# Low-pass block on eight cores: one scratch tensor with rows of 192 channels in place of two with 128 and 64

## The chip, the cores and the metric

The kernel runs on the eight cores of one Trainium2 chip. Each core works on two of the sixteen images and nothing is exchanged between cores. The metric is the device time of the slowest core, in microseconds. The time before is 302.09 us, the median of two runs (299.87 and 304.31).

## What is computed

For x of shape (16 images, 64 rows, 64 columns, 768 channels), float32:

```python
xs = einsum('bhwc,dc->bhwd', x, W1) + b1     # 768 -> 192 channels
xs = gelu(xs, approximate=False)
# per image and channel: 2-D FFT, keep the middle quarter of the frequencies,
# inverse FFT, real part, absolute value
xs = fft_low(xs)
xs = einsum('bhwd,cd->bhwc', xs, W2) + b2    # 192 -> 768 channels
return x + xs
```

The low pass is linear and separable but for a small term: it is a 64 x 64 matrix along the columns (w), another along the rows (h), and a correction by a few sums, which the kernel calls the corner. The 192 channels are treated as 128 "main" and 64 "rest" channels.

## The kernel before, in words

**Tiles and pairs.** An image has 32 tiles of 128 tokens; two tiles make a pair, so there are 16 pairs per image and 32 in all. Four tiles make a group, 8 per image. x lies in ten slots of one group each; the results are added into the same slots and stored from there, and a slot is loaded again when its group has been stored.

**Step A, per pair.** ScalarE (L450) and VectorE (L571) split x into a high and a low part. TensorE multiplies by W1 (L335, L336). VectorE adds the parts (L582, L586), ScalarE computes GELU twice (L457, L458), VectorE the low part (L592). TensorE filters the pair along w (`filter_w_pair`, L348 to L350). ScalarE copies the result from PSUM to one of three slots of the tile `filt` (`stage_filtered`, L464) and issues the writes to DRAM (`write_rows`, L469). ScalarE may copy into a slot only when the writes of the pair three before have landed (L463), and everything behind that copy in ScalarE's program waits with it.

**The turn through DRAM.** The filter along h needs another layout: positions of h on the partitions. The scratch tensors `rows` (main) and `rows_rest` (rest) have one place per tile of the pair (t), pair, partition p and channel. Partition p holds 32 columns of one of four (row, half of the columns) combinations, so a read of 32 successive p gives one partition of the tile `cols` (main, 32 x 128 values) or `cols_rest` (rest, 32 x 64 values). SP, which also issues all loads of x and all stores, reads the scratch in chunks of pairs (`read_cols`, L249 to L260). A chunk of four pairs lands on 32 partitions, every second one from each of two transfers per tensor. The chunks are pairs 0 to 3, 4 to 7, 8 to 11, 12 to 14, and 15 alone (L42); SP waits until the pairs of a chunk have landed in DRAM before it issues the reads.

**Step Y, per image.** TensorE filters along h: twelve banks of four columns each, 4 for the rest channels first and then 8 for the main channels (`y_bank`, L362 to L375). Ahead of the first bank it waits for all chunks (L364 to L366). VectorE adds the corner (L608) and ScalarE takes the absolute value (L476).

**Step B, per group.** Six units, one for each 128 of the 768 output channels: y is split into high and low parts (L487, L500, L617, L625), TensorE multiplies by W2 (L392, L393, L400, L401, L408), VectorE adds b2 and x (L637), and SP stores.

**The order** is written out by hand (`ORDER`, L55 to L61). The first image's pairs run first. Its last row is written in step A 17; then steps A 18 and A 19, which belong to the second image, stand ahead of the first Y. Steps A 20 to A 31 run among the groups B 0 to B 5 of the first image. After A 31 come two units of B 6, the last filter along w ("F"), ten units of B 6 and B 7 but for two of the latter, and the second Y. The first two chunks of the first image are read in the middle of the loads of x (L289), the others when all loads in hand are issued (L291); those of the second image behind the last reload (L299 to L301).

Of the kernel before, what the change touches and what calls it, by code (L numbers as in the profile page):

```python
# [18 lines left out]
F32 = mybir.dt.float32  # L19
# [4 lines left out]
P = 128  # L24
CORES = 8
BATCH, H, W, C, D = 16, 64, 64, 768, 192
IMAGES = BATCH // CORES
KC = C // P
DR = D - P
# [5 lines left out]
ALL_PAIRS, ALL_GROUPS = IMAGES * PAIRS, IMAGES * GROUPS  # L35

WTOP, WW = 2, W // 2
RW = 2 * WTOP
MAIN_BANKS = WW // 4
REST_BANKS = WW // 8  # L40
Y_BANKS = MAIN_BANKS + REST_BANKS
CHUNKS = ((0, 4), (4, 8), (8, 12), (12, 15), (15, 16))  # L42
FILT_SLOTS = 3

CORNER = 4 * 4 * WTOP
# [57 lines left out]
def lowpass_kernel(nc, xt, w1t, b1, w2t, b2, filter_w, filter_h, filter_corner, out):  # L103

    rows = nc.dram_tensor("rows", (2, ALL_PAIRS, P, P), F32, kind="Internal").ap()
    rows_rest = nc.dram_tensor("rows_rest", (2, ALL_PAIRS, P, DR), F32, kind="Internal").ap()

    ctx = ExitStack()
    with ctx:  # L110
        def sb(name, shape, dt=F32):
            return ctx.enter_context(nc.sbuf_tensor(name, shape, dt))

        def sem(name):
            return ctx.enter_context(nc.semaphore(name))
# [17 lines left out]
        filt = sb("filt", [P, FILT_SLOTS, 2, D])  # L133
# [6 lines left out]
        cols = sb("cols", [P, WW, P])  # L140
        cols_rest = sb("cols_rest", [P, WW // 2, 2 * DR])
# [39 lines left out]
        s_fs = sem("filtered_staged")  # L181
        s_fw = [sem(f"rows_written{n}") for n in range(FILT_SLOTS)]
        s_cols = [sem(f"cols_loaded{c}") for c in range(len(CHUNKS))]
        s_diff = sem("corner_diff")
        s_acc = sem("corner_acc_done")
        s_cmm = sem("corner_sums_done")
# [15 lines left out]
        def x_tile(t):  # L202

            return x[:, t // GTILES % X_SLOTS, t % GTILES, :, :]
# [18 lines left out]
        def y_parts_before(b):  # L223
            return b + 2 * -(-b // GROUPS)

        @block.sync
        def _(sp):
            def load(a):
                g, pair = divmod(a, 2)
                tiles = slice(2 * pair, 2 * (pair + 1))  # L230
                sp.dma_start(x[:, g % X_SLOTS, tiles, :, :].rearrange("p t k n -> p (t k n)"),
                             xt[g, :, tiles, :, :].rearrange("p t k n -> p (t k n)")).then_inc(s_x[a % (2 * X_SLOTS)], 16)

            def store(b, first, end):
                sp.wait_ge(s_add, KC * b + end)
                s = b % X_SLOTS
                sp.dma_start(out[b, :, :, first:end, :].rearrange("p t k n -> p t (k n)"),
                             x[:, s, :, first:end, :].rearrange("p t k n -> p t (k n)")).then_inc(s_out[s], 16)

            def store_group(b):  # L240
                store(b, 0, HALF)
                store(b, HALF, KC)

            def reload(g):
                sp.wait_ge(s_out[g % X_SLOTS], 2 * 16)
                load(2 * g)
                load(2 * g + 1)

            def read_cols(i, c):  # L249
                first, end = (PAIRS * i + q for q in CHUNKS[c])  # L250
                for n in range(FILT_SLOTS):
                    sp.wait_ge(s_fw[n], 2 * 16 * len(range(n, end, FILT_SLOTS)))
                if c == 0 and i > 0:
                    sp.wait_ge(s_ylo, y_parts_before(GROUPS * i))
                    sp.wait_ge(s_yrest, 2 * GROUPS * i)
                places = 2 * WTOP
                for t in range(2):
                    for part, source in ((cols, rows), (cols_rest, rows_rest)):
                        sp.dma_start(part[2 * places * CHUNKS[c][0] + t:2 * places * CHUNKS[c][1]:2, :, :].rearrange("p w d -> p (w d)"),  # L259
                                     source[t, first:end, :, :].rearrange("q (n w) d -> (q n) (w d)", w=WW)).then_inc(s_cols[c], 16)  # L260

            for n in range(2):
                k = slice(HALF * n, HALF * (n + 1))
                sp.dma_start(w1f[:, k, :], w1t[:, k, :]).then_inc(s_w1[n], 16)
                sp.dma_start(x_tile(0)[:, k, :].rearrange("p k n -> p (k n)"), xt[0, :, 0, k, :].rearrange("p k n -> p (k n)")).then_inc(s_x0[n], 16)
            for t in range(1, 3):
                sp.dma_start(x_tile(t).rearrange("p k n -> p (k n)"), xt[0, :, t, :, :].rearrange("p k n -> p (k n)")).then_inc(s_x0[t + 1], 16)
            sp.dma_start(b1_rows[:], b1).then_inc(s_b1, 16)
            sp.dma_start(fwf, filter_w).then_inc(s_fwf, 16)
            sp.dma_start(x_tile(3).rearrange("p k n -> p (k n)"), xt[0, :, 3, :, :].rearrange("p k n -> p (k n)")).then_inc(s_x0[4], 16)  # L270
            load(2)
            for a in range(3, 2 * X_SLOTS):
                if a > X_AHEAD:
                    sp.wait_ge(s_m1, 2 * (a - X_AHEAD))
                if a == 2 * (X_SLOTS - 2):
                    sp.wait_ge(s_w1lo, 2)
                    sp.wait_ge(s_fwlo, 1)
                if a == 2 * (X_SLOTS - 1):
                    sp.wait_ge(s_w2lo, KC)
                load(a)  # L280
                if a == W2_AFTER:
                    sp.dma_start(w2f[:, 0, :], w2t[0:P, :]).then_inc(s_const, 16)
                    for n in range(2):
                        sp.dma_start(w2f[DR * n:DR * (n + 1), 1, :], w2t[P:D, :]).then_inc(s_const, 16)
                if a == W2_AFTER + 1:
                    sp.dma_start(fh[:], filter_h).then_inc(s_const, 16)
                    sp.dma_start(fc[:], filter_corner).then_inc(s_const, 16)
                    sp.dma_start(b2_cols[:], b2).then_inc(s_const, 16)
                if a in COLS_AFTER:  # L289
                    read_cols(0, COLS_AFTER[a])  # L290
            for c in range(len(COLS_AFTER), len(CHUNKS)):  # L291
                read_cols(0, c)
            store_group(0)
            for b in range(1, ALL_GROUPS - X_SLOTS):
                store(b, 0, HALF)
                reload(X_SLOTS + b - 1)
                store(b, HALF, KC)
            reload(ALL_GROUPS - 1)
            for c in range(len(CHUNKS) - 1):  # L299
                read_cols(1, c)  # L300
            read_cols(1, len(CHUNKS) - 1)  # L301
            store(6, 0, HALF)
            store(6, HALF, KC)
            for b in range(7, ALL_GROUPS - 1):
                store_group(b)
            for k in range(KC):
                store(ALL_GROUPS - 1, k, k + 1)
            for s in range(X_SLOTS):
                stores = sum(KC if b == ALL_GROUPS - 1 else 2 for b in range(s, ALL_GROUPS, X_SLOTS))
                sp.wait_ge(s_out[s], 16 * stores)  # L310

        @block.tensor
        def _(pe):
# [48 lines left out]
            def y_bank(i, n):  # L362

                if n == 0:  # L364
                    for chunk in s_cols:
                        pe.wait_ge(chunk, 4 * 16 * (i + 1))  # L366
                if n >= O_BANKS:
                    pe.wait_ge(s_yev, Y_BANKS * i + n - O_BANKS + 1)
                elif i >= 1:
                    pe.wait_ge(s_add, UNITS_BEFORE_Y - O_BANKS + n + 1)  # L370
                hidden, _ = y_bank_of(n)
                o = ps_o[(n + Y_FIRST) % O_BANKS]
                for j in range(4):
                    ins = nc.tensor.matmul(o[:, j * P:(j + 1) * P], hidden[:, j, :], fh[:], start=True, stop=True)  # L374
                ins.then_inc(s_y, 1)  # L375
# [62 lines left out]
        def _(act):  # L438
# [21 lines left out]
            def stage_filtered(a):  # L460
                act.wait_ge(s_f, a + 1)
                if a >= FILT_SLOTS:
                    act.wait_ge(s_fw[a % FILT_SLOTS], 2 * 16 * (a // FILT_SLOTS))  # L463
                nc.scalar.activation(filt[:, a % FILT_SLOTS, :, :].rearrange("p t d -> p (t d)"), ps_f[a % 2][:, 0:2 * D], ACT.Copy).then_inc(s_fs, 1)  # L464

            def write_rows(a):
                act.wait_ge(s_fs, a + 1)
                for part, channels in ((rows, slice(0, P)), (rows_rest, slice(P, D))):
                    act.dma_start(part[:, a, :, :].rearrange("t p d -> p t d"), filt[:, a % FILT_SLOTS, :, channels]).then_inc(s_fw[a % FILT_SLOTS], 16)  # L469

            def make_absolute(i, n):
                act.wait_ge(s_yev, Y_BANKS * i + n + 1)
# [48 lines left out]
            for step, n, *blocks in ORDER:  # L521
                if step == "A":
# [14 lines left out]
                    if W2_IN <= n < W2_IN + KC:  # L537
                        c = slice((n - W2_IN) * P, (n - W2_IN + 1) * P)
# [9 lines left out]
                elif step == "Y":  # L548
                    first, second, last = y_parts(GROUPS * n)
# [220 lines left out]
```

## Time and profile before

| | |
|---|---|
| median of two runs | 302.09 us |
| profiled execution | 302.25 us |
| span of its slowest core (core 1) | 300.4 us |
| spans of the eight cores | 287.9 to 300.4 us |
| TensorE busy | 276.8 us (92%) |
| VectorE busy | 231.7 us (77%) |
| ScalarE busy | 133.9 us (45%) |
| DMA packets | 43,814 with 64.86 MB; under 512 B 11,280 |
| SP's queue (q1) | 26,384 packets, 58.29 MB, 64.0% of 16 engines' span |
| ScalarE's queue (q10) | 17,408 packets, 6.30 MB, 8.6% |

The profile is of one execution. The span is the time from the first to the last instruction of a core; the profiled execution's time is a little longer. PE is TensorE, DVE VectorE, ACT ScalarE; SPq and ACTq are the DMA issues on SP's and ScalarE's queues. A busy share says nothing of which engine set the end: the waits and their places do. The clock that TensorE was granted is given as a share of full speed.

### The profile page before, as it was taken

Reading aid. Unit: us, or ns where it says so; the run is one execution under the profiler, and the core shown is the slowest. Engines: PE = TensorE matmul, PEld = TensorE weight load, DVE = VectorE, ACT = ScalarE, POOL = GpSimd, SP = SyncE. Lnnn points to the kernel's source line nnn. Section 1 sums busy time; section 2 is a strip of 40 time slices with the busy share of each in tenths; the row PEclk is TensorE's granted clock in tenths of the full one; section 3 lists DMA queues with packets and bytes.
Section 4 is the critical chain, followed back from the end, with each engine's and each line's share of the span. In section 5 each row is a group of like instructions: output and inputs, shape, how many; then the busy total and the mean of one; then the engine's idle time right before and its main releaser. Section 6 shows DMA issues by size and latency. Waiting matters only on the chain.

```text
span 300.4 us, 4432 instructions; the slowest of 8 cores (287.9 to 300.4 us)
## 1 busy us (share of the span) xinstructions
PE 276.8 (92%) x1562; PEld 248.3 (83%) x1562; DVE 231.7 (77%) x409; ACT 133.9 (45%) x250; POOL 56.1 (19%) x74
## 2 busy tenths in 40 slices
PE   7789999979996599999999999997969999999994
PEld 5679999969995597788979899996849988888883
DVE  2689999969975177988897979993555897888873
ACT  3567667667673066116274546654004822211100
POOL 0014335747523000000041111543100000000000
PEclk9999999999999599999999999998997999999999
DMA  7999999996686000579799999798645046666668
GB/s 159 301 310 286 268 303 206 323 306 203 176 220 146 15 0 0 210 188 330 243 304 333 308 257 323 208 234 182 155 140 212 0 164 234 233 218 238 234 230 236
DMA packets 43814, 64.86 MB, mean 216 GB/s; under 512 B 11280, under 2 KB 38544, under 8 KB 43280
## 3 DMA queue, kind: packets, MB, share of 16 engines
q1 hardware_dynamic: 26384, 58.29, 64.0%
q10 hardware_dynamic: 17408, 6.30, 8.6%
q8 instruction: 12, 0.20, 0.3%
q14 instruction: 10, 0.08, 0.1%
HBM read 33.12 MB, written 31.46 MB: 215 GB/s over the span
## 4 chain that ended last, share of the span: by engine, by line
PE 48%; DMA 29%; DVE 8%; SPq 4%; ACT 4%; issue 3%; ACTq 1%; POOL 1%; DVEq 0%
DMA rows_rest<-filt 13%; PE ps_o L374 8%; DMA x<-xt_dram 7%; PE ps_h L335 7%; DMA out_dram<-x 6%; PE ps_o L392 5%; PE ps_o L400 5%; PE ps_o L393 5%; PE ps_o L401 5%; PE ps_o L408 5%; PE ps_h L336 3%; DMA cols_rest<-rows_rest 3%; DVE xlo L571 2%; ACT xhi L450 2%; SPq L259 2%
## 5 line engine op out<-in xcount | busy, mean ns | idle before, releaser
L335 PE MATMUL ps_h<-w1s,xhi 128*128 128x384 f32 x384 | 111.7, 358 | 2.4 <-DVE xlo L645 2.1
L336 PE MATMUL ps_h<-w1s,xlo 128*128 128x192 f32 x384 | 96.1, 250 | 0.0
L637 DVE SCALAR_TENSOR_TENSOR x<-ps_o,b_cols,x 128x512 f32<-128x512 f32 x96 | 69.2, 746 | 19.1 <-PE ps_o L408 18.9
L335 PEld LDWEIGHTS ps_h<-w1s,xhi 128*128 128x128 f32 x384 | 72.2, 188 | 4.2 <-issue 3.7
L336 PEld LDWEIGHTS ps_h<-w1s,xlo 128*128 128x128 f32 x384 | 73.3, 191 | 0.2
L571 DVE TENSOR_TENSOR xlo<-x,xhi 128x768 fp32r<-128x768 f32 (+1 forms) x65 | 63.4, 978 | 7.5 <-ACT xhi L450 7.5
L450 ACT ACTIVATE xhi<-x 128x768 fp32r<-128x768 f32 (+1 forms) x65 | 52.3, 814 | 22.3 <-DMA x<-xt_dram 16.4
L699 POOL TENSOR_TENSOR diff<-hid 128x192 f32<-128x192 f32 x30 | 22.1, 736 | 130.3 <-ACT hid L458 130.3
L392 PE MATMUL ps_o<-y_rest,w_hi 128*128 128x512 f32 x96 | 38.8, 405 | 0.3 <-DVE x L637 0.3
L393 PE MATMUL ps_o<-y_rest,w_lo 128*128 128x512 f32 x96 | 38.4, 400 | 0.0
L400 PE MATMUL ps_o<-y_hi,w_hi 128*128 128x512 f32 x96 | 38.4, 400 | 0.0
L401 PE MATMUL ps_o<-y_hi,w_lo 128*128 128x512 f32 x96 | 38.3, 399 | 0.0
L408 PE MATMUL ps_o<-y_lo,w_hi 128*128 128x512 f32 x96 | 38.0, 399 | 0.0
L487 ACT ACTIVATE y_rest<-cols_rest 64x256 fp32r<-64x256 f32 x32 | 13.3, 414 | 49.1 <-PE ps_o L408 48.9
L457 ACT ACTIVATE hid_hi<-hid 128x384 fp32r<-128x384 f32 x32 | 16.8, 525 | 32.6 <-DVE hid L586 30.5
L582 DVE TENSOR_TENSOR hid<-ps_h,b_rows 128x192 f32<-128x192 f32 x64 | 22.5, 351 | 7.1 <-PE ps_h L336 6.7
L592 DVE TENSOR_TENSOR hid_lo<-hid,hid_hi 128x384 fp32r<-128x384 f32 x32 | 22.3, 697 | 4.0 <-ACT hid L458 3.9
L701 POOL TENSOR_TENSOR corner_acc<-corner_acc,diff 128x192 f32<-128x192 f32 x30 | 24.5, 816 | 2.4
L586 DVE TENSOR_TENSOR hid<-ps_h,hid 128x192 f32<-128x192 f32 x64 | 22.6, 353 | 1.2
L392 PEld LDWEIGHTS ps_o<-y_rest,w_hi 128*128 128x128 f32 x96 | 18.4, 191 | 5.0 <-DVE x L637 0.8
L400 PEld LDWEIGHTS ps_o<-y_hi,w_hi 128*128 128x128 f32 x96 | 18.3, 191 | 4.7 <-ACT y_hi L500 0.3
L408 PEld LDWEIGHTS ps_o<-y_lo,w_hi 128*128 128x128 f32 x96 | 18.2, 190 | 4.5
(46 smaller groups left out, 274.2 us busy)
## 6 DMA issues: line engine op xcount, KB each, us to landing
x<-xt_dram SPq DMA_DIRECT2D x30, 768.0 KB, 8.1
out_dram<-x SPq DMA_DIRECT2D x30, 768.0 KB, 5.0
rows<-filt ACTq DMA_DIRECT2D x32, 128.0 KB, 5.4
cols<-rows SPq DMA_DIRECT2D x12, 256.0 KB, 9.1
rows_rest<-filt ACTq DMA_DIRECT2D x32, 64.0 KB, 7.2
cols_rest<-rows_rest SPq DMA_DIRECT2D x12, 128.0 KB, 9.2
out_dram<-x SPq DMA_DIRECT2D x6, 256.0 KB, 3.0
x<-xt_dram SPq DMA_DIRECT2D x3, 384.0 KB, 7.6
```

Of the source, the lines that this page charges most:

```text
L335: nc.tensor.matmul(h[:, 0:2 * D], hi, w1s[:, k, :], start=k == 0, stop=False)
L336: ins = nc.tensor.matmul(h[:, D:2 * D], lo, w1s[:, k, 0:D], start=False, stop=k == KC - 1)
L374: ins = nc.tensor.matmul(o[:, j * P:(j + 1) * P], hidden[:, j, :], fh[:], start=True, stop=True)
L392: nc.tensor.matmul(o[:], w2_hi[:, 1, c], both, start=True, stop=False)
L393: nc.tensor.matmul(o[:], w2_lo[:, 1, c], both, start=False, stop=False)
L400: nc.tensor.matmul(o[:], w2_hi[:, 0, c], hi, start=False, stop=False)
L401: nc.tensor.matmul(o[:], w2_lo[:, 0, c], hi, start=False, stop=False)
L408: nc.tensor.matmul(o[:], w2_hi[:, 0, c], lo, start=False, stop=True).then_inc(s_o, 1)
L450: nc.scalar.activation(xhi[:, t % X_TILES, k, :], x_tile(t)[:, k, :], ACT.Copy).then_inc(s_xhi, 1)
L571: nc.vector.tensor_tensor(xlo[:, t % X_TILES, k, :], x_tile(t)[:, k, :], xhi[:, t % X_TILES, k, :].bitcast(F32), ALU.subtract).then_inc(s_ ...
L637: nc.vector.scalar_tensor_tensor(x_unit, ps_o[u % O_BANKS][:].rearrange("p (t n) -> p t n", t=GTILES), b2_cols[:, k:k + 1], x_unit, ALU.ad ...
L701: nc.gpsimd.tensor_tensor(corner_acc[:, 0:D], corner_acc[:, 0:D], diff[:], ALU.add).then_inc(s_acc, 1)
```

## The change

The two scratch tensors become one with 192 channels per place, so a pair is written with one transfer, in runs of 768 bytes (two per partition). The reads take 128 or 64 of the 192 channels of each place, so they consist of runs of 512 or 256 bytes. The last two chunks become one of four pairs. In each chunk the rest channels are read first and have semaphores of their own; the first bank of Y waits for these, and the first main bank for the main channels.

```diff
-CHUNKS = ((0, 4), (4, 8), (8, 12), (12, 15), (15, 16))
+CHUNKS = ((0, 4), (4, 8), (8, 12), (12, 16))
...
-    rows = nc.dram_tensor("rows", (2, ALL_PAIRS, P, P), F32, kind="Internal").ap()
-    rows_rest = nc.dram_tensor("rows_rest", (2, ALL_PAIRS, P, DR), F32, kind="Internal").ap()
+    rows = nc.dram_tensor("rows", (2, ALL_PAIRS, P, D), F32, kind="Internal").ap()
...
+        s_cols_rest = [sem(f"cols_rest_loaded{c}") for c in range(len(CHUNKS))]
...
                 for n in range(FILT_SLOTS):
-                    sp.wait_ge(s_fw[n], 2 * 16 * len(range(n, end, FILT_SLOTS)))
+                    sp.wait_ge(s_fw[n], 16 * len(range(n, end, FILT_SLOTS)))
...
-                for t in range(2):
-                    for part, source in ((cols, rows), (cols_rest, rows_rest)):
-                        sp.dma_start(part[2 * places * CHUNKS[c][0] + t:2 * places * CHUNKS[c][1]:2, :, :].rearrange("p w d -> p (w d)"),
-                                     source[t, first:end, :, :].rearrange("q (n w) d -> (q n) (w d)", w=WW)).then_inc(s_cols[c], 16)
+                for part, channels, landed in ((cols_rest.rearrange("p w (v d) -> p (w v) d", v=2), slice(P, D), s_cols_rest[c]), (cols, slice(0, P), s_cols[c])):
+                    for t in range(2):
+                        sp.dma_start(part[2 * places * CHUNKS[c][0] + t:2 * places * CHUNKS[c][1]:2, :, :],
+                                     rows[t, first:end, :, channels].rearrange("q (n w) d -> (q n) w d", w=WW)).then_inc(landed, 16)
...
                 if n == 0:
+                    for chunk in s_cols_rest:
+                        pe.wait_ge(chunk, 2 * 16 * (i + 1))
+                if n == REST_BANKS:
                     for chunk in s_cols:
-                        pe.wait_ge(chunk, 4 * 16 * (i + 1))
+                        pe.wait_ge(chunk, 2 * 16 * (i + 1))
...
                 if a >= FILT_SLOTS:
-                    act.wait_ge(s_fw[a % FILT_SLOTS], 2 * 16 * (a // FILT_SLOTS))
+                    act.wait_ge(s_fw[a % FILT_SLOTS], 16 * (a // FILT_SLOTS))
...
-                for part, channels in ((rows, slice(0, P)), (rows_rest, slice(P, D))):
-                    act.dma_start(part[:, a, :, :].rearrange("t p d -> p t d"), filt[:, a % FILT_SLOTS, :, channels]).then_inc(s_fw[a % FILT_SLOTS], 16)
+                act.dma_start(rows[:, a, :, :].rearrange("t p d -> p t d"), filt[:, a % FILT_SLOTS, :, :]).then_inc(s_fw[a % FILT_SLOTS], 16)
```

## Rows read from the trace of the kernel before

**Rows 1.** Spans of cores (us) and mean granted TensorE clock.
```profile
core 1: 300.4 us, clock 0.977
...
core 6: 291.5 us, clock 0.987
core 7: 287.9 us, clock 0.993
```

**Rows 2.** Waits: total us, times, longest; cores 1, 6 and 7 in turn.
```profile
PE ps_o L374 <- DMA cols_rest<-rows_rest: 8.4, 2, 5.7
...
PE ps_o L374 <- DMA cols_rest<-rows_rest: 7.5, 2, 6.0
...
PE ps_o L374 <- DMA cols_rest<-rows_rest: 4.0, 2, 2.4
```

**Rows 3.** Core 1 by stretches: length, busy per engine, clock, DMA share, GB/s.
```profile
101.00:114.10 13.10, 13.05 (x96) 12.94 (x97) 8.29 (x13) 6.93 (x13) 0.00 (x0) 0.83 0.01 1
...
207.60:222.60 15.00, 14.96 (x60) 12.06 (x60) 8.57 (x16) 1.81 (x4) 2.82 (x5) 0.89 0.53 125
...
225.30:237.70 12.40, 12.40 (x97) 12.40 (x98) 8.29 (x13) 6.95 (x13) 0.00 (x0) 0.87 0.36 129
```

**Rows 4.** The two Y stages of core 7 by stretches.
```profile
95.30:106.30 11.00, 10.98 (x97) 10.86 (x97) 8.29 (x13) 7.01 (x13) 0.89 (x2) 1.00 0.01 2
212.80:225.20 12.40, 12.36 (x97) 12.39 (x98) 8.29 (x13) 6.97 (x13) 0.00 (x0) 0.88 0.32 118
```

**Rows 5.** Core 1 in order of time at the first Y: start, length, instruction.
```profile
86.12 0.87 ACTq L469 DMA_DIRECT2D rows_rest<-filt  x1
...
90.34 0.83 SPq L259 DMA_DIRECT2D cols<-rows  x1
...
95.38 0.56 SPq L259 DMA_DIRECT2D cols_rest<-rows_rest  x1
...
101.05 3.33 PE L374 MATMUL ps_o<-fh,cols_rest 128*128 128x128 f32 x14 [5.75 <-DMA cols_rest<-rows_rest]
```

**Rows 6.** Core 1 in order of time at the second Y.
```profile
213.79 0.49 ACTq L469 DMA_DIRECT2D rows_rest<-filt  x1
...
219.33 0.59 SPq L259 DMA_DIRECT2D cols<-rows  x1
...
225.29 1.62 PE L374 MATMUL ps_o<-fh,cols_rest 128*128 128x128 f32 x6 [2.65 <-DMA cols_rest<-rows_rest]
```

**Rows 7.** Core 1 in order of time where ScalarE waits for a slot.
```profile
65.00 0.45 PE L348 MATMUL ps_f<-hid_hi,fw_hi 128*128 128x384 f32 x1 [2.08 <-DVE hid_lo L592]
...
189.72 1.00 ACTq L469 DMA_DIRECT2D rows_rest<-filt  x1
...
204.55 0.49 ACT L464 ACTIVATE filt<-ps_f 128x384 f32<-128x384 f32 x1 [3.93 <-DMA rows_rest<-filt]
...
207.64 0.47 PE L348 MATMUL ps_f<-hid_hi,fw_hi 128*128 128x384 f32 x1 [2.01 <-DVE hid_lo L592]
```

**Rows 8.** DMA between 86.5 and 90: packets, MB, share; landing us.
```profile
q10 hardware_dynamic: 1442, 0.50, 60.0%
...
rows_rest<-filt ACTq DMA_DIRECT2D x1, 64.0 KB, 4.7
```

**Rows 9.** DMA between 295 and 299.5, the last stores.
```profile
q1 hardware_dynamic: 2278, 1.13, 87.2%
```

**Rows 10.** DMA issues, KB and median landing; for rows_rest smallest, median, largest.
```profile
cols_rest<-rows_rest SPq DMA_DIRECT2D x12, 128.0 KB, 9.2
out_dram<-x SPq DMA_DIRECT2D x6, 256.0 KB, 3.0
...
DMA to landing us min/median/max: 1.8/7.4/14.7
```

**Rows 11.** DMA between 207 and 209.5: packets, MB, share; landing us.
```profile
q1 hardware_dynamic: 71, 0.49, 99.0%
...
cols<-rows SPq DMA_DIRECT2D x1, 256.0 KB, 4.6
```

## The prediction

> **What bounds it now.** I read the list of cores first, because the time is that of the slowest: core 1 needs 300.4 us, core 6 291.5 and core 7 287.9 [rows 1]. The profiled execution took 302.25 us, 1.85 more than core 1's span; the median of the two runs shown is 302.09, so a sum made against this execution needs no other correction.
>
> Then the waits on TensorE, on three cores [rows 2]. The two Y stages (the row filter, line 374) wait for the read of the rest channels: 8.4 us on core 1, 7.5 on core 6, 4.0 on core 7. TensorE has nothing else to do there, since all later work needs y. Third, the table by stretches [rows 3, 4]: behind such a wait the granted clock falls to its lower level, 1.2 instead of 2.4 GHz, for a part of the stage. A Y stage at the full clock took 11.00 us on core 7; with a part at the lower one it took 13.10 and 12.40 on core 1 and 12.40 on core 7. So each wait costs up to 2.1 us more than its length.
>
> Fourth, the order of events at the stages of core 1. In Y0, pair 15's second write is issued at 86.12, the first of eight reads of the last two chunks goes out at 90.34 and the last at 95.38, and TensorE, done with its tiles at 95.30, starts at 101.05 [rows 5]. In Y1 the last write is issued at 213.79, the reads follow at 219.33, and TensorE waits 2.65 us [rows 6].
>
> Fifth, a loss that is no part of Y. A slot of the staging tile is free again only when its two writes have landed. The write issued at 189.72 held ScalarE until 204.55, 3.93 us of it idle; TensorE lost 2.01 us to that at 207.64 and ran the next stretch of 15.00 us at a mean clock of 0.89 (1.65 us). The same had cost 2.08 us at 65.00 [rows 3, 7].
>
> **What all of it is worth.** Core 1: 5.75 + 2.1 in Y0, 2.65 + 1.4 in Y1, 2.08 + 2.01 + 1.65 from the held slots, together 17.6, which leaves 282.8. Core 6: 7.5, and some 1.4 of clock as core 7 shows it once, leaves 282.6. Core 7: 4.0 + 1.4 leaves 282.5. Three cores so far apart now end alike: these waits make nearly all of the difference between cores, and 282.7 is the floor below which TensorE's own work allows nothing.
>
> **The write.** Per pair, 256 runs of 512 bytes and 256 of 256 become 256 runs of 768, in one issue on ScalarE's queue instead of two (the issue that goes ran beside other work, and I count nothing for it). A window that holds almost only writes shows 1442 packets that filled 60% of 16 engines for 3.5 us, 23.3 ns each [rows 8]; 512-byte runs alone, in the last stores, took 27.6 ns (87.2% of 16 engines for 4.5 us, 2278 packets) [rows 9]. By these two lengths a longer run costs little more than a short one: about 36 ns for 768 bytes, 256 of them in place of 512 at 23.3, some 0.17 us of all 16 engines saved per pair. That is small. What matters is how long a write lands: from 1.8 us to 14.7 [rows 10]. The long ones are those beside loads and reads, so I take it that packets of the two queues take turns, and that half the packets need half the turns. The bounds: unchanged (14.75 us for the one issued at 189.72), or down to the 1.8 of an undisturbed one. I take half, 7.4: it lands at 197.1, before ScalarE asks for the slot at 200.6. Both held slots go: 5.7 us on core 1.
>
> **The read.** A chunk of four pairs was 64 large packets, each of 8 or 16 KB on one partition; now it is 2048 runs, 1024 of 256 bytes and 1024 of 512, or 64 and 64 for each DMA engine. The issue stays one instruction, 0.56 to 0.83 us on SP [rows 5, 6]: stores of 512 runs are issued and land in 3.0 us [rows 10], of which 32 x 27.6 ns = 0.9 are runs and 2.1 are fixed. No row shows a read in such short runs beside other traffic. From below: 64 x 27.6 ns = 1.8 us for the rest and as much for the main channels. From above: the median landing of the present reads, 9.2 us [rows 10], most of which is queueing behind other transfers. A present read in a quiet stretch landed in 4.6 us, and such reads moved 0.49 MB in 2.5 us at 99% busy [rows 11], which would give the 524 KB of the main channels 2.7. The ends at the Y stages are quiet in that way, so I take 2.1 + 1.8 for the rest, and 2.1 + 2.7 for the main part behind it.
>
> **Y0 on core 1.** With no faster write at all, pair 15 lands 4.7 us after 86.12 [rows 8], at 90.8. SP now issues four reads and not eight: rest at 90.8 and 91.4, main at 92.0 and 92.6. The rest lands at 91.4 + 3.9 = 95.3, just when TensorE is done; the main part at 92.6 + 4.8 = 97.4, while the four rest banks, at the full clock a third of the 11.00 us, keep TensorE until 99.0. So the late 12-to-16 chunk, which now holds four pairs behind the last write where it held one, is covered by the rest banks; were they not there, it would cost 2.1. With the faster write there are 1 to 2 us to spare. The wait of 5.75 and the low clock behind it go.
>
> **Y1 on core 1.** The last write landed 5.5 us after its issue beside the reads of chunk 12 to 15. Those reads are gone; between 1.8 and 5.5 I take 3.5. Reads then start at 213.8 + 3.5 = 217.3, the rest lands at 217.9 + 3.9 = 221.8, before TensorE is done with its units at 225.29 - 2.65 = 222.6. At 5.5 it would be 223.8, a wait of 1.2. The wait of 2.65 and the clock behind it go.
>
> **Edits at nothing.** The four added waits on TensorE for the main chunks and the extra semaphores are passed when everything has landed; cover gone, the price is the 2.1 above. SP's wait on the last pair before the whole chunk holds back only stores of groups whose units are not made yet.
>
> The sum on core 1 is all 17.6, on the two others 8.9 and 5.4, and the slowest ends at 282.8 + 1.85 = 284.6. Some of eight cores will keep a late write or a short wait; I leave one of the 1.65 to 2 us kind: **286 us**. Likeliest alone: 283 to 290.
>
> The Trainium skill, "DMA: Bandwidth & Descriptors", section "Specifications", says that below 512 bytes a DMA engine does a read-modify-write, which speaks against the 256-byte reads. Rows 8, where half of the packets have 256 bytes, show a lower mean than that of the 512-byte runs, so for writes to DRAM the trace does not agree. Were each such run as dear as two, the rest would land 1.8 us later: by that the estimate would be 289.
>
> **Rivals.**
> (a) Writes land no faster, because the turns and not the packets set it. For it: the longest landings stand beside loads. Then the held slots stay (5.7), and 1.2 of wait with its 1.4 of clock stays in Y1: 302.25 - 17.6 + 5.7 + 2.6 = **293**. 0.17.
> (b) The short runs land like the present reads, 9.2 us after issue: the rest at 100.6 in Y0 (0.4 gained) and 227.1 in Y1 (1.8 lost); only the held slots are won besides: 302.25 - 5.7 - 0.4 + 1.8 = **298**. Against it: the 4.6 us in a quiet stretch. This is also the case in which the change doesn't do what it says. 0.12.
> (c) **Slower.** A run read from DRAM into one partition costs far more than a stored one, as all 128 of an engine's runs go to a single partition, one after another. With X ns for a run, the main part lands 2.1 us and 128 X after the last issue, at 94.7 + 128 X in Y0 and 221.2 + 128 X in Y1. Eight of the twelve banks are main ones, two thirds of 11.00 us, so before the change they began 7.3 us ahead of the ends of the stages at 114.1 and 237.7 [rows 3], at 106.8 and 230.4. That is reached at X = 95 and 72 ns, on the mean 83, three times the 27.6 measured. The held slots won give 5.7 more, 22 ns; from about 105 ns a run the kernel is slower, each further ns costing 2 x 0.128 us. At 150 ns it is 302.25 + 0.256 x 45 = **314**. Against it: nothing in the rows makes a run of this length cost even 30 ns. 0.11.
>
> **Numbers.** Forecast 0.60, (a) 0.17, (b) 0.12, (c) 0.11. Two per cent, about what a measurement of this kernel can tell from no change (its two runs are 1.5% apart), is 296.05 at one end and 308.1 at the other: faster 0.77 (forecast and a), same 0.12, slower 0.11. The range, 283 to 298, holds the forecast, (a) and about half of (b).
>
> **What would show it.** Right: TensorE's waits at line 374 for the rest channels under 1 us per stage and both Y stages near 11 us; no ScalarE wait for the staging tile above 1 us; writes landing in a median under 5; spans of the cores within 4 us of each other near 283 to 286; packets up by 7,680 (16,384 runs read for 512 large ones, 8,192 runs written for 16,384). Wrong: a wait of TensorE for the main chunks in the middle of Y, which means X well above 28 ns (c); the rest landing 9 us after issue (b); ScalarE still held at the staging tile (a). The forecast also fails if the time won at Y comes back later, as a wait for x where the second image is reloaded behind the first stores.

## The result and the profile after

The changed kernel takes 288.18 us against 301.45 for the kernel before in the same series (medians). Three of the change's eleven executions were slow, 304 to 317 us, with cores of one die at a lower clock, and the ratios and the differences of medians from here on leave such executions out. The ratio is 0.9538 with a 95% interval of 0.9494 to 0.9582, and the median of the change is 286.8 us. The forecast was 286 us, a ratio of 0.947 to the 302.09 shown. The profiled execution took 285.6 us.

The page of the changed kernel: its span, the busy time of the engines, the granted clock in 40 slices, and the chain that ended last, by engine; then that chain before the change.

```profile
span 283.8 us, 4393 instructions; the slowest of 8 cores (279.4 to 283.8 us)
...
PE 272.4 (96%) x1562; PEld 246.3 (87%) x1562; DVE 231.0 (81%) x409; ACT 133.7 (47%) x250; POOL 55.5 (20%) x74
...
PEclk9897999999999999999999999999999999999999
...
PE 88%; DMA 4%; DVE 4%; SPq 2%; issue 1%; ACT 0%; DVEq 0%
```
```profile
PE 48%; DMA 29%; DVE 8%; SPq 4%; ACT 4%; issue 3%; ACTq 1%; POOL 1%; DVEq 0%
```

The chain is TensorE's own work for 88% of the span, with 4% of DMA; before it was 48% and 29%. Each is the chain of the slowest core, 5 now and 1 before. On core 5 the clock falls only in the second and the fourth slice, at the start of the kernel, and not behind the two Y stages. The cores answer to [rows 1]:

```profile
core 1: 279.8 us, clock 1.000
...
core 5: 283.8 us, clock 0.988
core 6: 279.6 us, clock 0.999
core 7: 283.0 us, clock 0.998
```

Core 1 loses 20.6 us, core 6 11.9, core 7 4.9. Next, the waits for the reads at Y, which answer to [rows 2], on cores 0 and 1, and the wait of ScalarE for the staging tile on core 7 (total us, times, longest):

```profile
PE ps_o L377 <- DMA cols_rest<-rows: 1.7, 1, 1.7
...
PE ps_o L377 <- DMA cols_rest<-rows: 0.2, 1, 0.2
...
ACT filt L467 <- DMA rows<-filt: 3.7, 2, 2.8
```

Core 0 has the longest Y wait that is left; cores 2, 4, 5 and 6 have none, and all that are left are in the first Y. Core 7 has the only large slot wait. The Y stages of core 1 by stretches (length, busy time of TensorE, weight loads, VectorE, ScalarE, GpSimd, clock, DMA share, GB/s):

```profile
91.25:102.20 10.95, 10.92 (x96) 10.81 (x97) 8.39 (x14) 7.88 (x15) 1.18 (x2) 1.00 0.19 36
206.15:217.10 10.95, 10.95 (x98) 10.91 (x98) 9.04 (x14) 6.99 (x13) 0.00 (x0) 1.00 0.49 184
```

Both Y stages run at the full clock in 10.95 us, where [rows 3] had 13.10 and 12.40. Next, core 6 in the late part of step A, before and after: the first matmul of the same two filters along w, and before the change ScalarE's copy behind a held slot.

```profile
59.53 0.36 PE L348 MATMUL ps_f<-hid_hi,fw_hi 128*128 128x384 f32 x1
...
60.92 0.49 ACT L464 ACTIVATE filt<-ps_f 128x384 f32<-128x384 f32 x1 [1.70 <-DMA rows_rest<-filt]
...
93.15 0.36 PE L348 MATMUL ps_f<-hid_hi,fw_hi 128*128 128x384 f32 x1
```
```profile
58.64 0.36 PE L348 MATMUL ps_f<-hid_hi,fw_hi 128*128 128x384 f32 x1
...
90.64 0.36 PE L348 MATMUL ps_f<-hid_hi,fw_hi 128*128 128x384 f32 x1
```

The same eight pairs take core 6 32.00 us where they took 33.62.

Core 1 at the first Y in order of time, to be held against [rows 5]: start, length, instruction.

```profile
81.52 0.37 ACTq L471 DMA_DIRECT2D rows<-filt  x1
...
85.92 1.19 SPq L259 DMA_DIRECT2D cols_rest<-rows  x2
87.15 1.27 SPq L259 DMA_DIRECT2D cols<-rows  x2
...
91.28 3.81 PE L377 MATMUL ps_o<-fh,cols_rest 128*128 128x128 f32 x32 [0.16 <-DMA cols_rest<-rows]
94.92 7.31 PE L377 MATMUL ps_o<-fh,cols 128*128 128x128 f32 x64
```

The write at 81.52 is that of pair 15. From it to the first bank it is 9.8 us; it was 14.9 from the second write. The DMA view of core 1: the queue of writes over the whole span and the median landing of writes; then, between 80 and 94 us, the landing of the main and the rest read at this Y; then SP's queue in two stretches, one with nearly all rest runs (87.6 to 89.6) and one with nearly all main runs (90 to 92.5); last, SP's queue on core 7 between 206.5 and 207, where it carries main runs alone.

```profile
q10 hardware_dynamic: 8704, 6.29, 7.6%
...
rows<-filt ACTq DMA_DIRECT2D x32, 192.0 KB, 6.5
```
```profile
cols<-rows SPq DMA_DIRECT2D x2, 256.0 KB, 5.8
cols_rest<-rows SPq DMA_DIRECT2D x2, 128.0 KB, 4.4
```
```profile
q1 hardware_dynamic: 916, 0.24, 52.0%
...
q1 hardware_dynamic: 753, 0.37, 101.8%
```
```profile
q1 hardware_dynamic: 253, 0.13, 88.6%
```

Written packets are exactly half (17,408 before). A rest run of 256 bytes takes 0.52 x 16 x 2.0 us / 916 = 18 ns of an engine, a main run of 512 bytes 1.018 x 16 x 2.5 / 753 = 54 ns beside a few writes (packets overlap, so a share can pass 100%). The 54 is no fixed price: on core 7, where the share stays under 100%, the same runs took 0.886 x 16 x 0.5 / 253 = 28 ns. In the stretch of the 54 the engines are full, and a run's time includes that of others beside it.

### The profile page after: what moved, and what is told of

Read it like the earlier page. It is cut to its first block, busy times and chain, and to the rows that moved or that the text cites. A ratio compares the mean times of both kernels' runs of the same rounds, so it can differ in the third digit from the quotient of the medians.

```text
span 283.8 us, 4393 instructions; the slowest of 8 cores (279.4 to 283.8 us)
## 1 busy us (share of the span) xinstructions
PE 272.4 (96%) x1562; PEld 246.3 (87%) x1562; DVE 231.0 (81%) x409; ACT 133.7 (47%) x250; POOL 55.5 (20%) x74
## 2 busy tenths in 40 slices
DMA packets 50981, 64.85 MB, mean 229 GB/s; under 512 B 10768, under 2 KB 46224, under 8 KB 50960
## 3 DMA queue, kind: packets, MB, share of 16 engines
q1 hardware_dynamic: 42256, 58.29, 70.5%
## 4 chain that ended last, share of the span: by engine, by line
PE 88%; DMA 4%; DVE 4%; SPq 2%; issue 1%; ACT 0%; DVEq 0%
PE ps_h L335 24%; PE ps_h L336 11%; PE ps_o L395 8%; PE ps_o L403 8%; PE ps_o L404 8%; PE ps_o L396 8%; PE ps_o L377 8%; PE ps_o L411 8%; DMA x<-xt_dram 4%; PE ps_f L348 2%; PE ps_f L350 2%; PE ps_f L349 2%; DVE xlo L573 1%; DVE x L639 1%; DVE hid_lo L594 1%
## 5 line engine op out<-in xcount | busy, mean ns | idle before, releaser
L335 PE MATMUL ps_h<-w1s,xhi 128*128 128x384 f32 x384 | 114.3, 365 | 2.6 <-DVE xlo L647 2.6
L336 PE MATMUL ps_h<-w1s,xlo 128*128 128x192 f32 x384 | 97.5, 254 | 0.0
L335 PEld LDWEIGHTS ps_h<-w1s,xhi 128*128 128x128 f32 x384 | 73.7, 192 | 4.1 <-DVE w1s L645 3.4
L336 PEld LDWEIGHTS ps_h<-w1s,xlo 128*128 128x128 f32 x384 | 74.9, 195 | 0.2
L573 DVE TENSOR_TENSOR xlo<-x,xhi 128x768 fp32r<-128x768 f32 (+1 forms) x65 | 62.6, 965 | 4.5 <-ACT xhi L453 4.5
L701 POOL TENSOR_TENSOR diff<-hid 128x192 f32<-128x192 f32 x30 | 20.4, 681 | 118.2 <-ACT hid L461 118.0
L703 POOL TENSOR_TENSOR corner_acc<-corner_acc,diff 128x192 f32<-128x192 f32 x30 | 23.9, 797 | 2.4
L594 DVE TENSOR_TENSOR hid_lo<-hid,hid_hi 128x384 fp32r<-128x384 f32 x32 | 22.9, 714 | 1.0 <-ACT hid L461 1.0
```

The lines of the kernel that those rows point to most:

```text
L335: nc.tensor.matmul(h[:, 0:2 * D], hi, w1s[:, k, :], start=k == 0, stop=False)
L336: ins = nc.tensor.matmul(h[:, D:2 * D], lo, w1s[:, k, 0:D], start=False, stop=k == KC - 1)
L573: nc.vector.tensor_tensor(xlo[:, t % X_TILES, k, :], x_tile(t)[:, k, :], xhi[:, t % X_TILES, k, :].bitcast(F32), ALU.subtract).then_inc(s_ ...
L594: nc.vector.tensor_tensor(hid_lo[:, a % 2, :, :], hid[:, a % 2, :, :], hid_hi[:, a % 2, :, :].bitcast(F32), ALU.subtract).then_inc(s_hlo, 1)
L703: nc.gpsimd.tensor_tensor(corner_acc[:, 0:D], corner_acc[:, 0:D], diff[:], ALU.add).then_inc(s_acc, 1)
```

## The experiments

Ratios are to the kernel before on the same chip, with the interval; the chips differ (its medians were 297.1 to 301.5 us), so ratios and not times are compared.

**The order without the layout.**

```diff
-    rows = nc.dram_tensor("rows", (2, ALL_PAIRS, P, D), F32, kind="Internal").ap()
+    rows = nc.dram_tensor("rows", (2, ALL_PAIRS, P, P), F32, kind="Internal").ap()
+    rows_rest = nc.dram_tensor("rows_rest", (2, ALL_PAIRS, P, DR), F32, kind="Internal").ap()
...
+                for part, source, landed in ((cols_rest, rows_rest, s_cols_rest[c]), (cols, rows, s_cols[c])):
```

> The two scratch tensors of before (two writes per pair, reads of 8 and 16 KB), with the order of the change: four chunks, rest channels first, two waits in Y. Theory 1 (the Y waits went by the order of the reads, the held slots by the halved number of written packets): TensorE's waits at Y under 2 us a core, ScalarE waits for the staging tile stay at 3 to 8 us a core, time 291 to 294 us. Theory 2 (the layout does nearly all, through shorter turns between the queues): Y waits of 3 us and more come back as well, 296 us or more. Theory 3 (the order does all): 288 us.

0.9744 (0.9691 to 0.9797). Y waits are gone but for 0.9 us on one core. ScalarE's waits for the staging tile stay on six cores, 1.0 to 5.6 us. Core 1:

```profile
ACT filt L468 <- DMA rows_rest<-filt: 5.2, 2, 4.7
```

So the order and the chunks remove the Y waits by themselves, and with three slots the held ones need the layout, as theory 1 says.

**The layout without the order.**

```diff
-CHUNKS = ((0, 4), (4, 8), (8, 12), (12, 16))
+CHUNKS = ((0, 4), (4, 8), (8, 12), (12, 15), (15, 16))
...
-                if n == REST_BANKS:
+                if n == 0:
                     for chunk in s_cols:
```
(and main and rest channels read in turn for each t, as before the change)

> The merged rows of the change (one write, reads of 512 and 256 bytes), with the five chunks of before, main and rest channels in turn, and one wait ahead of the first bank for everything. Theory 1: no ScalarE wait for the staging tile, but Y waits of 2 to 5 us per core stay in the first image, time 290 to 294. Theory 2: nearly the time of the change, 288 to 289. Theory 3: 300.

1.0133 (1.0074 to 1.0191), 1.3% slower than before. Half of theory 1 holds: five cores have no slot wait at all, the others 0.5 to 2.5 us. The other half fails by far: Y waits are not 2 to 5 us but 5.3 to 11.1, more than before. Core 1:

```profile
PE ps_o L378 <- DMA cols<-rows: 11.1, 2, 7.2
```

Theory 3, by which the layout does nothing, expected about the time of before; the layout does act, in both directions, and the kernel is slower than any theory said. Something in the chunks costs more with short runs than I had counted; the five-chunk run below finds it.

**Two writes into the merged rows.**

```diff
-                act.dma_start(rows[:, a, :, :].rearrange("t p d -> p t d"), filt[:, a % FILT_SLOTS, :, :]).then_inc(s_fw[a % FILT_SLOTS], 16)
+                for channels in (slice(0, P), slice(P, D)):
+                    act.dma_start(rows[:, a, :, channels].rearrange("t p d -> p t d"), filt[:, a % FILT_SLOTS, :, channels]).then_inc(s_fw[a % FILT_SLOTS], 16)
```

> The change, but each pair is written by two transfers into the merged rows, 512 and 256 bytes a run, as many packets as before; the reads stay short. Theory 1 (half the packets need half the turns): writes land in a median near 7 us again, ScalarE waits for the staging tile come back at 3 to 8 us a core, 290 to 293 us. Theory 2 (the turns became short because the reads did): writes land near 5.5 us, ScalarE waits under 1 us, 288 to 289 us.

0.9677 (0.9602 to 0.9753). The slot waits come back on all eight cores, once each, 0.5 to 4.9 us. Core 0, ScalarE and then TensorE:

```profile
66.45 0.49 ACT L467 ACTIVATE filt<-ps_f 128x384 f32<-128x384 f32 x1 [4.78 <-DMA rows<-filt]
...
69.54 0.44 PE L348 MATMUL ps_f<-hid_hi,fw_hi 128*128 128x384 f32 x1 [3.27 <-DVE hid_lo L595]
```

The reads are as short as in the change, so the writes, twice as many and in twice the packets, matter for the slots by themselves. The time agrees with theory 1 (290 to 293 us are 0.962 to 0.972 of the 301.45), though the interval overlaps that of the change measured again below. The landings decide nothing: their median over main and rest writes together, 5.7 to 6.2 us a core, lies between the numbers of the two theories.

**One write, long reads.**

```diff
+                for t in range(2):
+                    sp.dma_start(both[2 * places * CHUNKS[c][0] + t:2 * places * CHUNKS[c][1]:2, :],
+                                 rows[t, first:end, :, :].rearrange("q (n w) d -> (q n) (w d)", w=WW)).then_inc(s_cols_rest[c], 16)
```

> The change with its one write per pair, but each chunk is read in runs of 24 KB, all 192 channels of 32 positions in one piece, which puts the values at other places of the two tiles (the result is not the layer's), with one wait ahead of Y. Theory 1: the halved writes alone keep ScalarE's waits under 1 us; Y waits 1 to 3 us, 289 to 292. Theory 2: the long turns hold the writes, ScalarE waits of 2 us and more on several cores, 291 to 295.

0.984 (0.9794 to 0.9886). Slot waits on seven of eight cores, up to 9.6 us, and Y waits of 0.9 to 5.3 us. Cores 7 and 2:

```profile
ACT filt L464 <- DMA rows<-filt: 9.6, 3, 3.9
...
PE ps_o L374 <- DMA both<-rows: 5.3, 2, 3.3
```

For the slots theory 2 holds: few written packets beside long read packets are not enough either; with three slots both are needed. The time says less, as this edit also merges the two waits of Y: the run with that edit alone, below, has the same time (0.9803, intervals overlapping).

**The change again**, beside the next three on one chip.

> The change as it is, for comparison on one chip with the three that follow. From its first measurement a ratio of 0.949 to 0.958 to the kernel before; Y waits 0 to 1.7 us a core, ScalarE waits for the staging tile on at most two cores.

0.9575 (0.9517 to 0.9634). Y waits of 2.1, 0.9 and 2.7 us on cores 1, 4 and 7, none on the others; slot waits on cores 0, 1 and 2 (0.8, 3.2, 4.5 us). The ratio is as expected; of both kinds of wait a little more is left than expected.

**One wait ahead of Y.**

```diff
-                if n == REST_BANKS:
+                if n == 0:
                     for chunk in s_cols:
```

> The change, but TensorE waits for rest and main channels together ahead of the first bank of Y. Theory 1 (the rest banks cover the main read, 2.1 us by the prediction's working): Y waits 1.5 to 4 us a core in the first image, 3 to 6 us more than the change with the clock behind them, ratio near 0.97. Rival (the four issues in place of eight do it all, everything has landed in time anyway): as the change within 1 us.

0.9803 (0.9708 to 0.9897), 5.9 us slower than the change in medians. Y waits are 3.9 to 7.3 us a core, now for the main channels; core 2:

```profile
PE ps_o L377 <- DMA cols<-rows: 7.3, 2, 5.4
```

The cover by the rest banks is worth 2.3% of the time, at the upper end of the 3 to 6 us that theory 1 expected; its waits were expected shorter.

**Five chunks.**

```diff
-CHUNKS = ((0, 4), (4, 8), (8, 12), (12, 16))
+CHUNKS = ((0, 4), (4, 8), (8, 12), (12, 15), (15, 16))
```

> The change, with pairs 12 to 14 and 15 as two chunks again: eight issues ahead of each Y in place of four, rest first within each chunk. Theory 1, with 30 ns a run: 7.7 us in place of 3.8 on these engines, Y waits 2 to 6 us a core, 4 to 9 us more than the change. Rival (only what is behind the last write counts, and it is now one pair): Y waits gone on all cores, 0 to 2 us faster than the change.

0.9907 (0.9862 to 0.9951): nearly the whole gain is lost, 9.8 us in medians. Y waits are 5.5 to 9.4 us a core. Core 7's waits, and SP's queue on core 1 between 94 and 96, shortly ahead of its first bank at 96.74; then the packets of SP's queue over the whole span:

```profile
PE ps_o L377 <- DMA cols_rest<-rows: 9.4, 2, 6.0
```
```profile
q1 hardware_dynamic: 272, 0.10, 32.8%
```
```profile
q1 hardware_dynamic: 42256, 58.29, 68.1%
```

A third of the engine time is in use while TensorE waits; four full engines of sixteen would be 25%, or somewhat more, as packets overlap. The packets say more. The 64 writes of before are 16,384 runs and yet 17,408 packets, so each write has 16 packets more than runs, as many as there are engines. SP's queue carries eight reads more here than in the change, and eight times 16 would be 128 packets more; but it has 42,256 in both. So the chunk of three pairs and the pair alone together have only as many extra packets as one chunk of four, which fits 12 engines and 4. A pair alone then puts all its runs on four engines, and most of the others stand by. The Trainium skill, "DMA: Bandwidth & Descriptors", section "Why a DMA increments its semaphore by 16 and not by 1", says that a transfer uses the largest number of engines up to 16 that divides the slowest dimensions of both sides, and that it is the lowest-numbered ones: here four partitions, four engines, the same as the first four of the chunk before. The packet count and the 32.8% agree with the number; which engines they are, no run here shows. Theory 1 holds and costs a little more than it expected. This is also most of why the layout alone lost: it has these chunks (3.3%) and the single wait (2.3%), and 0.9575 + 0.033 + 0.023 is its 1.013.

**Shorter main runs.**

```diff
-(cols, slice(0, P), s_cols[c])):
+*((cols[:, :, DR * v:DR * (v + 1)], slice(DR * v, DR * (v + 1)), s_cols[c]) for v in range(2))):
```

> The change, with the main channels read in two transfers of 256-byte runs each: 192 runs per engine and chunk in place of 128, six issues in place of four. The price of a run decides: at 20 to 40 ns (theory 1) the main channels land about 2 us later and stay behind the rest banks, within 1.5 us of the change; at 80 ns and more (rival c) they land 5 us later, a wait of TensorE in the middle of Y of 3 us and more, 5 us slower or more.

0.9619 (0.9541 to 0.9698), 1.9 us above the change in medians, with overlapping intervals, and no wait in the middle of Y above 0.6 us. The price that rival (c) needed is not there; the 1.5 us of theory 1 cannot be told from 1.9.

**Five slots of the staging tile.**

```diff
-FILT_SLOTS = 3
+FILT_SLOTS = 5
```

> The change with five slots of the staging tile instead of three. Theory 1 (the last losses ahead of Y are slots held by late writes on one or two cores): no ScalarE wait for the staging tile on any core, the slowest core 1 to 3 us better, ratio 0.945 to 0.953. Rival (what is left is the start of the kernel and the Y waits of 1 to 3 us): ratio as the change, 0.954 to 0.958.

0.958 (0.9533 to 0.9628), as the change. There is no slot wait on any core, but Y waits of 0.2 to 2.2 us are still there on four cores, the longest on core 1:

```profile
PE ps_o L377 <- DMA cols_rest<-rows: 2.2, 1, 2.2
```

The rival holds: what is left of the held slots does not set the time of the slowest core.

**Old rows, new order, five slots** (the first experiment with the edit of the last).

> The two scratch tensors of before, with the order of the change, and five slots of the staging tile. Theory 1 (the layout is worth only the held slots, the order only the Y waits): no ScalarE waits, Y waits under 1 us, and a ratio as the change or up to 0.5% better, 0.945 to 0.957. Rival (the halved writes also save time of the DMA engines): ratio 0.965 to 0.975, as with three slots.

0.9654 (0.9599 to 0.9708), on the chip of the last run. No slot waits, Y waits of 0.3 us on two cores, and yet not clearly the time of the change. ScalarE on core 1:

```profile
186.99 0.84 ACT L454 ACTIVATE xhi<-x 128x768 fp32r<-128x768 f32 x1 [3.88 <-DMA x<-xt_dram]
```

With the slots free, the same stretch now waits for x. Theory 1's range, up to 0.957, lies outside the interval, and the number is the rival's; its reason is not shown, since the interval overlaps both that of five slots with the merged rows and that of the first experiment.

**Old rows, rest first, five chunks** (the first experiment with the edit of the five-chunk run).

> The two scratch tensors of before, rest channels first and two waits, but the five chunks of before; three slots. Theory 1 (the last pair alone keeps four engines busy with a second chunk's load, in large runs as in short ones): Y waits 2 to 5 us a core, ratio 0.98 to 0.99. Rival (rest first is enough where the runs are large): Y waits under 1 us and 0.970 to 0.978.

0.9828 (0.9757 to 0.9899). The Y waits are back, 0.7 to 6.1 us on seven cores, where the first experiment had 0.9 on one and the rival expected under 1. So the pair alone is late with large packets too. In time the five chunks cost 0.8% here, though the intervals of the two runs overlap a little; with short runs they cost 3.3%.

**The third chunk earlier**, an attempt at the Y wait that is left.

```diff
-FILT_SLOTS = 3
+FILT_SLOTS = 5
...
-COLS_AFTER = {12: 0, 16: 1}
+COLS_AFTER = {12: 0, 16: 1, 17: 2}
```

> The change with five slots, and the third chunk of the first image read ahead of the last two loads of x, in the time in which SP waits for the low part of W2 (5.5 us), and not behind these loads, where its short runs stand beside the last writes. Theory 1 (what is left at the first Y is a late write of pair 15 beside the reads of the third chunk): Y waits under 0.5 us on all cores, spans 279 to 281, ratio 0.945 to 0.955. Rival (the loads of x for the tiles ahead of Y come later by the 3 to 4 us of the read): ScalarE waits for x of 3 us and more between 70 and 90 us, ratio 0.955 to 0.97.

0.9854 (0.9803 to 0.9904). No core waits at Y any more, as theory 1 said, and TensorE loses 4.1 to 7.0 us on every core a little earlier. Core 1, SP and ScalarE:

```profile
74.75 1.20 SPq L259 DMA_DIRECT2D cols_rest<-rows  x2
75.99 1.27 SPq L259 DMA_DIRECT2D cols<-rows  x2
77.36 1.09 SPq L231 DMA_DIRECT2D x<-xt_dram  x2
```
```profile
87.38 0.84 ACT L453 ACTIVATE xhi<-x 128x768 fp32r<-128x768 f32 x1 [7.98 <-DMA x<-xt_dram]
```

SP waits for the last pair of the chunk to be written, and the two loads of x stand behind that wait. The rival named the place; the price was twice what it said. No version tried beats the change.

## Why the prediction held, and where it did not

**Y waits: held.** The waits and the low clock behind them are gone on core 1, and the working's split is confirmed from both sides: the order alone removes them, and without the cover by the rest banks they return. Its times were tight. Pair 15's write landed hardly sooner, 4.4 us after its issue (81.52 to 85.92) for the 4.7 of before, and rest landed 5.3 us after the first issue (85.92 to 91.2) where 0.6 + 3.9 = 4.5 was worked out. So the 1 to 2 us to spare were not there, and up to 2.7 us of wait is left on some cores, above the 1 us named as the sign; with the old rows in the new order it was 0.9. The cover was priced at 2.1 us and is worth 5.9.

**The last chunk: right move, wrong reason.** I counted for four issues less, 2.4 us, and treated four pairs behind the last write as a cost to be covered. The runs show that four pairs cost an engine no more than one, and that the pair alone cost its four engines a second chunk's load. Without this step nearly all of the gain is lost (0.9907).

**The price of a run: the term was split wrongly.** Worked out: 27.6 ns for a rest run and, from the 2.7 us, 42 for a main run. At this Y core 1 shows 18 and 54. The sum for a chunk, 4.5 us, is 4.6 measured (64 x 72 ns); as the two parts miss in opposite directions, that is luck. Rival (c) needed 105. The rule of the Trainium skill, "DMA: Bandwidth & Descriptors", section "Specifications", of a read-modify-write below 512 bytes, weighed in the prediction, does not show in the reads either: the 256-byte run takes 18 ns and the 512-byte one 28 where the engines are not full, as much as a stored one. In the stretch of the 54 ns the main run takes twice the time of a stored one. The Trainium skill, "SBUF — State Buffer", section "Door 1: The DMA port swizzle (why `[64,N]` ≈ `[32,N]`)", says that the bandwidth depends on how many of 16 ports the partitions reach; a chunk's 32 partitions would reach eight, and 148 GB/s (0.37 MB in 2.5 us) against the 251 of the last stores [rows 9] would fit that. But core 7 moved 0.13 MB of the same runs in 0.5 us, about 260 GB/s, into 32 partitions as well, and no run moved the partitions; what fills the engines at 148 stays open.

**Held slots: held for core 1, and the reason is half of it.** "Half the packets need half the turns" put the long landings at 7.4 us. The longest is 10.4 on core 1 (14.7 before) and 9.3 to 11.6 on all but core 7, where it is 14.3 (10.1 to 14.7 when measured again); the median on core 1 fell from 7.2, that of the rest writes, to 6.5 and not under 5. The step worked because the wait has a threshold: copies into the staging tile follow each other every 4.0 us (core 0 at 42.44, 46.76, 50.76, 54.76), so three slots give about 12 us, and only landings beyond that cost anything. Two writes (longest 11.3 to 15.8) and long reads (11.2 to 14.8) are about it or over it, the change mostly just under. Summed over the eight cores, ScalarE waited 42.2 us for slots before, 26.0 with the order alone, 21.1 with two writes and 30.3 with long reads, but 0.7 to 9.8 in the six traces with three slots, one write and short reads. That the reads had to become short as well was not in the working; it counted turns of the written packets alone. What the waits are worth in time is not shown clear of noise: with the old rows in the new order, five slots instead of three gained about 2.7 us (0.9744 to 0.9654, intervals overlapping) where 5.7 were priced on core 1.

**The floor: missed by 3 us.** 282.7 us was called a floor, and four cores ended between 279.4 and 279.8, with the slowest at 283.8. The sum had taken off held slots on core 1 alone, while ScalarE waited for them on cores 6 and 7 too (4.5 and 5.3 us in all), and it left out the short stalls of TensorE behind them: core 6 lost 1.6 us over eight pairs, the 33.62 against 32.00 above, part of it behind the 1.70 us at 60.92. Where the rest of the 3 us was lost is open. So the 286 came out near the profiled execution (285.6) by luck, by two misses that cancel: a floor 3 us too high, and leftovers larger than allowed. The leftover of the slowest core, 5, is not a late write but the start, where TensorE waits and its clock falls twice ahead of 26 us:

```profile
7.00:14.00 7.00, 4.99 (x24) 4.41 (x23) 4.05 (x9) 3.28 (x7) 0.00 (x0) 0.84 1.01 302
...
21.00:26.00 5.00, 4.63 (x20) 4.67 (x21) 3.57 (x8) 3.32 (x6) 1.19 (x2) 0.66 0.96 288
```

No edit of the change stands there, and in the execution before, core 5 ran both stretches at the full clock, while core 4 had a mean of 0.82 in the first.

**The layout and the order do not add.** Order alone 2.6% faster, layout alone, with the five chunks and the single wait, 1.3% slower, together 4.3 to 4.6% faster. The layout is worth 1.7% on top of the order (0.9575 against 0.9744, intervals apart). How much of that is slots and how much x arriving earlier, as the run with old rows and five slots hints, stays open.

**Packets**: 50,981 against 43,814, up 7,167. The 7,680 forecast left out that half of the small packets that end the writes, 512, go too.

## What to carry to other kernels

When a gather through DRAM ends a stage, look at which engines the last transfers use: a small last chunk with few partitions can be slower than a large one that uses all sixteen. Read first what the consumer works on first, with a semaphore of its own, and let that work cover the rest. A buffer with n slots hides landings up to n periods and nothing beyond, so the longest landing decides and not the median.

## What the runs showed that I had not expected

SP is held while it issues reads of short runs behind a busy queue: the issue takes 0.61 us in the median and up to 3.15 on core 1, where before the longest issue of a rest read was 1.60.

```profile
L259 SPq DMA_DIRECT2D cols_rest<-rows x16: 538/612/3152, 43.3 to 199.8; - x16
L259 SPq DMA_DIRECT2D cols<-rows x16: 611/632/1504, 45.4 to 201.4; - x16
```

(Duration in ns, smallest, median, largest; first and last start in us.) The 3.15 stands behind the last load of x, so no load came late by it; no run isolates what the others cost. And a run of 256 bytes read from DRAM took 18 ns of a DMA engine, where one of 512 bytes took 28 to 54.
